# Attention steps of one key chunk by 512 queries, with a unit's sums in two PSUM banks

## What was changed

For all units but the last eight, a step is one key chunk of 128 by all 512 queries. The score step has two matmuls of 512 columns (one for each head) in place of four of 256; the exp keeps its 128x1024; the value step keeps eight matmuls of 65 columns. The sums of head 0 now stand in bank 0 and those of head 1 in bank 1 for the whole unit, so both are in use by every unit and both are normalised after its last step. The first value step of a unit is issued one step late, behind the fill of that step; in paired windows the two fills are issued ahead of the two value steps. Each head's first value matmul waits for that head's normalisation of the unit before.

```diff
--- before.py
+++ after.py
@@ -287,8 +287,10 @@
             u, st = divmod(s, NST)
             wi, fc = divmod(u, NFC)
             k = s - wi * NFC * NST
-            if st % 8 == 7:
+            if s >= NGL and st % 8 == 7:
                 self.dve[s].append(("norm", s // 8))
+            elif s < NGL and st == NST - 1:
+                self.dve[s] += [("norm", 2 * u), ("norm", 2 * u + 1)]
             if 8 <= s < 72 and s % 4 == 0:
                 self.pool[s].append(("wu" if s < 40 else "wf", (s - 8) // 4 % 8))
             if wi == 0 and fc == 7 and st < 8:
@@ -508,12 +510,20 @@
             u, sub, j = tt.step(s)
             b, w, fc = u // 32, (u // 8) % 4, u % 8
             ps = psS[s % 2]
-            if u == 0 and sub == 0:
-                e.wait_ge(f_ev, max(tt.at[("Q", 0, 0, 0)], tt.at[("K", 0, 0, (2 * j + 1) // 4)]) + 1)
-            elif sub == 0 and j == 0:
+            if u == 0:
+                e.wait_ge(f_ev, max(tt.at[("Q", 0, 0, 0)], tt.at[("K", 0, 0, s // 4)]) + 1)
+            elif s % NST == 0 or (s >= NGL and sub == 0 and j == 0):
                 e.wait_ge(f_ev, max(tt.at[("Q", b, w, fc)], tt.at[("K", b, fc, 3)]) + 1)
             if s >= 2:
                 e.wait_ge(p_exp, s - 1)
+            if s < NGL:
+                k0, q0 = fc * T + s % NST * 128, (u % QR) * 512
+                e.matmul(ps[:, 0:512], kfm[0:64, k0:k0 + 128], qf[0:64, q0:q0 + 512],
+                         start=True, stop=True, tile_position=(0, 0), skip_group_check=True)
+                e.matmul(ps[:, 512:1024], kfm[64:128, k0:k0 + 128], qf[64:128, q0:q0 + 512],
+                         start=True, stop=True, tile_position=(64, 0), skip_group_check=True
+                         ).then_inc(s_mm, 1)
+                return
             q0 = (u % QR) * 512 + sub * 256
             for i in range(2):
                 k0 = fc * T + (2 * j + i) * 128
@@ -525,20 +535,40 @@
                              tile_position=(64, 0), skip_group_check=True)
             m.then_inc(s_mm, 1)
 
+        def av_unit(s):
+
+            u, kc = divmod(s, NST)
+            b, w, fc = u // 32, (u // 8) % 4, u % 8
+            p = pt[s % 4]
+            if s == 0:
+                e.wait_ge(ones_v, 1)
+            if u == 0:
+                e.wait_ge(f_ev, tt.at[("V", 0, 0, kc // 2)] + 1)
+            elif kc == 0 and w == 0 and fc % 2 == 0:
+                e.wait_ge(f_ev, tt.at[("V", b, fc // 2, 7)] + 1)
+            e.wait_ge(p_exp, s + 1)
+            for h in range(2):
+                if kc == 0 and u:
+                    e.wait_ge(nrm, 2 * u - 1 + h)
+                v0 = (kc * 16 + fc * 2 + h) * 65
+                for qb in range(4):
+                    m = e.matmul(psO[h][:, qb * 66:qb * 66 + 65],
+                                 p[:, h * 512 + qb * 128:h * 512 + (qb + 1) * 128],
+                                 vp[:, v0:v0 + 65], start=(kc == 0 and qb == 0),
+                                 stop=(kc == NTC - 1), skip_group_check=True)
+            m.then_inc(av_mm, 1)
+
         def av_step(s):
 
+            if s < NGL:
+                av_unit(s)
+                return
             u, sub, j = tt.step(s)
-            b, w, fc = u // 32, (u // 8) % 4, u % 8
+            fc = u % 8
             n = s // 8
             ps, p = psO[n % 2], pt[s % 4]
-            if s == 0:
-                e.wait_ge(ones_v, 1)
-            if j == 0 and n >= 2:
+            if j == 0:
                 e.wait_ge(nrm, n - 1)
-            if u == 0 and sub == 0:
-                e.wait_ge(f_ev, tt.at[("V", 0, 0, j)] + 1)
-            elif sub == 0 and j == 0 and w == 0 and fc % 2 == 0:
-                e.wait_ge(f_ev, tt.at[("V", b, fc // 2, 7)] + 1)
             e.wait_ge(p_exp, s + 1)
             for i in range(2):
                 kc = 2 * j + i
@@ -675,22 +705,36 @@
         def paired(s):
             return s // (NFC * NST) % NW == 0
 
+        def fill(s):
+            for g, lo, hi in tt.fill[s]:
+                group(g, lo, hi)
+
         for s in range(NG):
+            first_of_unit = 0 < s < NGL and s % NST < 2
             if paired(s):
-                if s % 2 == 0:
-                    for k in (s + 2, s + 3):
-                        if k >= 4:
-                            s_step(k)
-                    av_step(s)
-                    av_step(s + 1)
-            else:
-                if s + 2 < NG:
-                    s_step(s + 2)
+                if s % 2:
+                    continue
+                for k in (s + 2, s + 3):
+                    if k >= 4:
+                        s_step(k)
+                if first_of_unit:
+                    fill(s)
+                    fill(s + 1)
                 av_step(s)
-            if not paired(s) or s % 2:
-                for k in ((s - 1, s) if paired(s) else (s,)):
-                    for g, lo, hi in tt.fill[k]:
-                        group(g, lo, hi)
+                av_step(s + 1)
+                if not first_of_unit:
+                    fill(s)
+                    fill(s + 1)
+                continue
+            if s + 2 < NG:
+                s_step(s + 2)
+            if first_of_unit and s % NST == 0:
+                fill(s)
+                continue
+            if first_of_unit:
+                av_step(s - 1)
+            av_step(s)
+            fill(s)
         for g in tt.tail:
             group(g, 0, tt.parts(g))
         for k in range(2):
@@ -839,17 +883,26 @@
 
             u, sub, _ = tt.step(8 * n)
             ps, j = psO[n % 2], n % 2
+            if 8 * n < NGL:
+                o3 = ps[:, 0:264].rearrange("p (qb c) -> p qb c", qb=4)
+                e.wait_ge(av_mm, (u + 1) * NST)
+                own.tick(e.reciprocal(rct[j][:], o3[:, :, 64]))
+                own.wait()
+                if u >= 2 and j == 0:
+                    e.wait_ge(f_mm, tt.at[("A", 2 * (u - 2) + 1)] + 1)
+                e.tensor_tensor(ob[u % 2][:].rearrange("p (qb h s) -> p qb h s", qb=4, h=2)
+                                [:, :, j, :], o3[:, :, 0:64],
+                                bass.AP(rct[j], 0, [[4, 128], [1, 4], [0, 64]]),
+                                ALU.mult).then_inc(nrm, 1)
+                return
             o4 = ps[:, 0:264].rearrange("p (h qb c) -> p h qb c", h=2, qb=2)
             e.wait_ge(av_mm, (n + 1) * 8)
             own.tick(e.reciprocal(rct[j][:].rearrange("p (h qb) -> p h qb", h=2),
                                   o4[:, :, :, 64]))
             own.wait()
-            if 8 * n >= NGL:
-                if n - 2 >= NGL // 8:
-                    e.wait_ge(f_mm, tt.at[("A", n - 2)] + 1)
-                else:
-                    e.wait_ge(f_mm, tt.at[("A", 2 * (u - 2) + 1)] + 1)
-            elif u >= 2 and sub == 0:
+            if n - 2 >= NGL // 8:
+                e.wait_ge(f_mm, tt.at[("A", n - 2)] + 1)
+            else:
                 e.wait_ge(f_mm, tt.at[("A", 2 * (u - 2) + 1)] + 1)
             e.tensor_tensor(ob[u % 2][:, sub * 256:(sub + 1) * 256].rearrange(
                                 "p (qb h s) -> p h qb s", qb=2, h=2),
```

## The computation

```python
# x: 16 sequences x 2048 tokens x 1024; 16 heads of 64
keys, queries, values = x @ triu(Wk).T, x @ tril(Wq).T, x @ Wv.T     # x = layernorm(input)
dot = einsum('bqhs,bkhs->bhqk', queries, keys) / sqrt(64)
out = einsum('bhqk,bkhs->bqhs', softmax(dot), values).reshape(b, t, e)
attn = out @ Wu.T + bu
x = x + layernorm(attn)
h = layernorm(x)
ffn = h @ weight.T + (sum over the 16 blocks of 64 of h) @ disha
x = x + layernorm(ffn)
```

## The kernel as it stood

| what | value |
|---|---|
| time, median of 3 runs | 1387.07 us (1386.05 to 1479.85) |
| profiled execution: its own time, span | 1381.87 us, 1380.3 us |
| spans of the eight cores | 1373.5 to 1380.3 us |
| TensorE matmul busy | 1233.7 us (89%) |
| ScalarE busy | 1038.3 us (75%), 1000.3 us of it in the exps |
| VectorE busy | 762.0 us (55%) |
| chain that ended last | PE 65%, DVE 11%, ACT 9%, issue 8%, DMA 5% |

### Its profile

The page is one execution under the profiler, slowest core; times in us unless marked ns, Lnnn a source line. Parts: engine busy times, 40 slices in busy tenths (PEclk is TensorE's granted clock), DMA queues, the critical chain, the costliest instruction groups (busy, mean ns, idle before and its releaser), DMA issues.

```text
span 1380.3 us, 42458 instructions; the slowest of 8 cores (1373.5 to 1380.3 us)
## 1 busy us (share of the span) xinstructions
PE 1233.7 (89%) x15680; PEld 663.2 (48%) x15680; DVE 762.0 (55%) x1547; ACT 1038.3 (75%) x1075; POOL 122.5 (9%) x237
## 2 busy tenths in 40 slices
PE   3899998999989999999999888889998999999974
PEld 2556664444444444444665555444444444444431
DVE  5533434577657765765355555346553665376655
ACT  5666669888888989986645555788988988988740
POOL 2211100010101000000000000000000100000000
PEclk9999999999999999999999998899999999999986
DMA  7635413332242315431312101131213121311110
GB/s 206 128 59 87 76 24 80 87 99 79 81 119 75 107 52 161 98 82 42 81 23 37 44 18 37 38 74 45 64 30 79 27 59 36 92 53 52 56 68 31
DMA packets 86644, 96.13 MB, mean 70 GB/s; under 512 B 53424, under 2 KB 67760, under 8 KB 86448
## 3 DMA queue, kind: packets, MB, share of 16 engines
q1 hardware_dynamic: 73776, 75.58, 18.1%
q0 software_dynamic: 12672, 17.83, 9.3%
HBM read 82.38 MB, written 28.84 MB: 81 GB/s over the span
## 4 chain that ended last, share of the span: by engine, by line
PE 65%; DVE 11%; ACT 9%; issue 8%; DMA 5%; POOL 1%; DVEq 1%; ACTq 0%; POOLq 0%; SPq 0%
PE psO L549 17%; PE psS L520 16%; ACT pt L739 8%; PE psF L633 8%; PE psF L601 8%; PE psF L642 7%; PE psF L589 4%; PE psF L578 4%; DMA yt<-x 1%; DMA o_b<-obt 1%; DVE lnx L817 1%; DMA aot<-o_b 1%; DMA out<-xt 1%; DVE ft L835 1%; DVE yt L829 1%
## 5 line engine op out<-in xcount | busy, mean ns | idle before, releaser
L739 ACT ACTIVATE pt<-psS 128x1024 bf16<-128x1024 f32 x1024 | 1000.3, 1032 | 274.5 <-PE psS L523 244.3
L520 PE MATMUL psS<-qf,kfm 64*128 64x256 bf16 x2048 | 384.3, 275 | 36.6 <-ACT pt L739 32.9
L549 PE MATMUL psO<-vp,pt 128*128 128x65 bf16 x8192 | 415.3, 196 | 1.2 <-DVE vp L794 0.6
L549 PEld LDWEIGHTS psO<-vp,pt 128*128 128x128 bf16 x8192 | 306.4, 98 | 192.6 <-issue 192.4
L523 PE MATMUL psS<-qf,kfm 64*128 64x256 bf16 x2048 | 386.9, 276 | 0.0
L520 PEld LDWEIGHTS psS<-qf,kfm 64*128 64x128 bf16 x2048 | 124.1, 94 | 308.5 <-issue 288.9
L633 PE MATMUL psF<-wut,aot 128*128 128x512 bf16 x480 | 140.5, 386 | 17.8 <-DMA aot<-o_b 11.5
L642 PE MATMUL psF<-wft,lnx 128*128 128x512 bf16 x480 | 138.7, 382 | 3.5 <-DVE lnx L817 3.3
L601 PE MATMUL psF<-wvb,lnxt 128*128 128x256 bf16 x1024 | 122.1, 273 | 0.0
L523 PEld LDWEIGHTS psS<-qf,kfm 64*128 64x128 bf16 x2048 | 120.6, 94 | 0.0
L601 PEld LDWEIGHTS psF<-wvb,lnxt 128*128 128x128 bf16 x1024 | 96.5, 98 | 13.0 <-issue 0.2
(11 more groups left out here) (83 smaller groups left out, 884.4 us busy)
## 6 DMA issues: line engine op xcount, KB each, us to landing
xt<-x SPq DMA_DIRECT2D x60, 512.0 KB, 4.0
out<-xt SPq DMA_DIRECT2D x32, 512.0 KB, 2.7
aot<-o_b SPq DMA_DIRECT2D x30, 256.0 KB, 3.4
o_b<-obt SPq DMA_DIRECT2D x56, 128.0 KB, 2.5
wvb<-wv POOLq DMA_DIRECT2D x8, 512.0 KB, 5.8
ln_b<-lnt SPq DMA_DIRECT2D x16, 256.0 KB, 2.1
lnxt<-ln_b SPq DMA_DIRECT2D x16, 256.0 KB, 4.8
yt<-x SPq DMA_DIRECT2D x4, 512.0 KB, 8.7
```

The source lines that it names most:

```text
L520: e.matmul(ps[:, i * 256:(i + 1) * 256], kfm[0:64, k0:k0 + 128], qf[0:64, q0:q0 + 256], start=(i == 0), stop=True, tile_position=(0, 0), s ...
L549: m = e.matmul(ps[:, c0:c0 + 65], p[:, h * 512 + i * 256 + qb * 128: h * 512 + i * 256 + (qb + 1) * 128], vp[:, v0:v0 + 65], start=(kc == ...
L739: e.activation(pt[s % 4][:, :], psS[s % 2][:, :], AF.Exp, scale=SCALE).then_inc(p_exp, 1)
```

## On the chip

The kernel now needs 1.2% more time.

The changed kernel takes 1402.45 us (median of 4 runs, 1401.9 to 1404.15), the kernel before 1386.67 us: a ratio of 1.0116, with a 95% interval of 1.0103 to 1.013. That is 16 us slower, where 1385 us and a range of 1372 to 1400 us had been forecast. In some executions the cores of one die show a lower granted clock and the time is some per cent longer; the ratios leave such executions out, the medians do not.

What follows compares the result with a forecast made beforehand. The prediction took TensorE to set the pace in most windows where the change acts. About -7 us from score steps and +6 us from late normalisations meant no change: 1385 us, range 1372 to 1400 us.

Steps and rivals of the forecast that it cites:

- The gain of the score step: Score steps paced by TensorE: wider matmuls save about 0.01 us a step, 5 to 9 us over some 650 steps.
- The time that two normalisations need: At a unit's end: both take about 1.4 us after the last value matmul, just covered by about 1.55 us of TensorE work.
- The price of a late VectorE: Fill-heavy single-step windows: normalisations often come late, costing 0.2 us in each of about 32 units, 6 us.
- The slower way that was named: At unit ends: VectorE comes 0.6 us late in each of 32 units and holds up the fills, giving about 1404 us.
- paired windows cost nothing: Unit ends in paired windows: slack for the normalisations is twice as long, so they cost nothing.
- ScalarE's stretches feel nothing: Stretches with little fill: ScalarE sets the pace there and nothing of the change is felt.

## Looking back

### Why the prediction was wrong

The main cause of the 16 us is that TensorE now waits at the start of units until VectorE has normalised the unit before. A unit's sums stand in both banks, so its successor cannot begin its values until both are read. The profiled core shows 37 such waits, 26.9 us, the longest 4.2 us, where there were none, and five more, 4.8 us, under ScalarE's name. With the two heads' sums packed into one bank, so that units take turns with the banks, and with the rest of the change in place (the packing overwrites the softmax sum, so this kernel serves for its time alone), the 37 waits were gone and the kernel took 1389.48 us, 1.0021 of the kernel before in place of 1.0116: 13 of the 16 us come back. The waits are longer than what they cost, because others shrink beside them: the waits of TensorE's other work for VectorE fell from 49.4 to 32.0 us with the change and were back at 49.7 us with the packed banks (medians of the cores).

**The gain of the score step was mis-sized.** It was put at 0.01 us a step, 5 to 9 us in all, from two pairs of matmuls that start 0.12 us apart. The row has two decimals, and a difference of 0.01 us cannot be read from it. Over all steps the time from scores to values went from 0.325 to 0.322 us: 0.003 us by 896 steps is under 3 us. With four matmuls of 256 columns put back in the new step the kernel took 1401.03 us (1.0106, 1.0089 to 1.0123), no different.

**The time that two normalisations need was nearly right.** Where VectorE is free the second product is written 1.50 us after the last values (1.4 us had been forecast), and TensorE then stands for at most 0.2 us.

**The price of a late VectorE was mis-sized, and this decided the sign.** In windows where steps are issued singly it was taken as 0.2 us in each of 32 units, 6 us. Measured, the first values of units in those windows stood 20.9 us for it on the profiled core (with the waits under ScalarE's name). In both traces VectorE reaches the normalisation over 0.5 us late at 30 of 55 boundaries between units, by 1.2 us in the mean of all and by up to 4.5 us. That could have been read before: the pieces in front of the reciprocal last up to 1.28 us, and it had waited for sums in only 43 of 128 cases. The slower way that was named, VectorE late by 0.6 us in 32 units with the fills held up as well, came to 1404 us. It had the first half of the mechanism, and was weighed too lightly, but that its figure lies near 1402.45 us is in part luck: 32 times 0.6 us is 19 us, which gives 1404 us only on top of 1385 us, where 6 us of the same cost stand already, and the fills waited less for VectorE than before, not more (32.0 us against 49.4 us).

**That paired windows cost nothing was wrong.** In the first window of each batch, where two steps are issued together, the slack was taken as twice as long. But VectorE's queue has evictions in front of the normalisation, of fills that TensorE issues only after the unit's last values, so VectorE cannot be early: it came 3.2 to 4.5 us late at seven boundaries of the second batch's paired window. There the first values stood 9.5 us in all, one of them 4.20 us, the longest; in the first batch's paired window 1.6 us. The two windows became 4.2 and 2.3 us longer (222.5 us for 218.3 us, 191.6 us for 189.3 us; medians of the cores).

**That ScalarE's stretches feel nothing was right only in the sum.** The wait outlasts what ScalarE has in hand, and the clock falls behind it: units that ran at ScalarE's pace, 14.55 us, take 17.65, 17.42, 18.41 and 16.99 us at the starts of four windows (medians of the cores). The units behind them take 21.56, 17.08, 17.47 and 17.45 us in place of 23.31, 17.15, 22.97 and 22.70 us, so that the four pairs take 144.0 us in place of 144.3 us. The loss lies in the other units.

**The clock was in no term.** Its mean went from 0.976 to 0.970 on one die and to 0.967 on the other. Some of that goes with the waits: on the profiled core, between 340 and 1080 us, there are 13 stretches at 1.2 GHz, 61 us, against 7 and 38 us before and 10 and 48 us with the packed banks. Each of the 13 begins within 4 us of the start of an idle stretch of TensorE of 1.2 us or more, and 8 of those idle stretches are waits for the normalisation (two of them under ScalarE's name); 7 more idle stretches as long had no such sequel. The Trainium skill, "TensorE: Matmul & The Clock Gate", section "What's actually happening", says that the clock gate goes by how busy the engine has been; the trace agrees in so far. But with the wait taken away by the packed banks the mean of the whole span was still 0.967 and 0.968, so the waits do not explain all of it, and what the lower clock costs was not measured by itself.

**Late first values and wide steps are not the cause.** The new order alone, in the kernel before, took 1383.8 us (0.9981, 0.9969 to 0.9994); the changed kernel with narrow score matmuls took 1401.03 us, as said above.

What stays open is the rest. About 3 us are left with the packed banks. That kernel keeps one wait for a normalisation, 2.0 us long, where the last eight units with their older order begin, and the unit there takes 16.57 us in place of 14.62 us (medians of the cores); this wait was not taken away by itself. About 8 us are left when VectorE is kept free at unit ends in both kernels: 1375.95 us with the change (0.9935) and 1369.7 us without it (0.988). With the change 4.0 us of waits for normalisations remain on the profiled core (3.4 us in 12 waits at unit starts, 0.6 us where the last eight units begin); where the other half goes no run shows.

### What to carry to other kernels

A buffer that two stages take in turn hides how late the reader of it is. Before using both halves at once, measure the lateness at each boundary of the trace, from the last write to the start of the read, and count what stands ahead of the read in that engine's queue; here it was 1.2 us in the mean against a slack of 1.5 us for work of 1.5 us. A wait that appears is not yet a loss: count what other waits of the same engine lose beside it. The order of the reader's queue is worth as much as the change or more: letting no optional work stand in front of the normalisation took 26 us off the changed kernel and about 17 us off the one before. The Trainium skill, "Perfetto Trace Analysis", section "Optimization Strategy", reads the same gap repeating on the engine that should be full as a possible sign of too few buffers; the gaps in front of the value matmuls, 37 of them at unit starts, are of that kind.

### What the runs showed that was not expected

- Merging two back-to-back matmuls of 256 columns into one of 512 saves 0.003 us where TensorE is at full clock (0.325 to 0.322 us); weight loads that it also saves were hidden.
- The kernel before had about 17 us in VectorE's queue that no wait of a value matmul showed: keeping optional pieces out of the two steps before a unit's last normalisation, and that normalisation one step earlier in paired windows, took it to 0.988 of its time, 1366.94 to 1369.7 us.
- The loss of a unit can come back in the next: a unit that waited 1.76 us for its values (1.42 and 0.34) became 3.1 us longer and the unit behind it 1.8 us shorter, and at two other starts of windows the unit behind took over 5 us less, TensorE's wait for a DMA there having shrunk from 3.7 and 3.8 us to none and 1.3 us.
- Idle stretches of TensorE as short as 1.23 us were followed by half clock within 4 us (idle from 345.4 us, clock down at 348.5 us), though 7 of 20 stretches of 1.2 us or more were not.
